# Batch-major DRAM layout for the two intermediate spectra of a long-convolution kernel

### What does this kernel compute?

```python
v_fft = jnp.fft.rfft(v, n=n, axis=1)
output = v
for i in range(ORDER):
    h_fft = jnp.fft.rfft(coefs[:, :, i], n=n, axis=0)
    conv = jnp.fft.irfft(v_fft * h_fft[None], n=n, axis=1)[:, :L, :]
    output = x_branches[i] * conv
return output @ out_w + out_b
...
x = x + hyena(_layernorm(x))
x = x + ffn(_layernorm(x))
```

### Which lines change?

The DRAM tensors `spec1` and `spec3` had the row first and the batch inside (`[row, batch, channel]`); now the batch is first (`[batch, row, channel]`). The filter's spectrum loses its own tensor `spec_f` and becomes a ninth batch of `spec1`. In `front` one DMA stores both halves of four tiles, where there were two. In `middle` one DMA loads a group's nine pieces, where there were two, and the semaphores' counts follow. Matmuls, products and the order of the stages are as before.

```diff
--- before.py
+++ after.py
@@ -164,9 +164,8 @@
                          out_w, out_b, w_ad, b_ad, ids, weights, consts, out):
     ctx = ExitStack()
 
-    spec1 = nc.dram_tensor("spec1", [ROWS * N2, B, C], F32, kind="Internal").ap()
-    spec_f = nc.dram_tensor("spec_f", [ROWS * N2, C], F32, kind="Internal").ap()
-    spec3 = nc.dram_tensor("spec3", [ROWS * N2, B, C], F32, kind="Internal").ap()
+    spec1 = nc.dram_tensor("spec1", [GB, ROWS * N2, C], F32, kind="Internal").ap()
+    spec3 = nc.dram_tensor("spec3", [B, ROWS * N2, C], F32, kind="Internal").ap()
     gate_d = nc.dram_tensor("gate_d", [B, Q, P, SUB * C], F32, kind="Internal").ap()
     first_v = nc.dram_tensor("first_v", [B, C], F32, kind="Internal").ap()
     edge_f = nc.dram_tensor("edge_f", [2, P, T * C], F32, kind="Internal").ap()
@@ -300,7 +299,7 @@
                     sp.wait_ge(e1_done, t + 1)
                     sp.dma_start(edge_rows(1, t), e1[:, t % 3]).then_inc(e1_stored[t % 3], 16)
                     sp.wait_ge(s1_out, t + 1)
-                    sp.dma_start(spec_f.rearrange("(r h t) c -> t r h c", h=2, t=T)[t], s1o[:, t % 2]).then_inc(s1_stored[t % 2], 16)
+                    sp.dma_start(spec1[B].rearrange("(r h t) c -> t r h c", h=2, t=T)[t], s1o[:, t % 2]).then_inc(s1_stored[t % 2], 16)
                     if t in (3, 6):
 
                         kt = 2 + (3, 6).index(t)
@@ -611,9 +610,8 @@
                         return
                     slot = (t // SUB) % 2
                     sp.wait_ge(s_out, tile_no(b, t) + 1)
-                    rows = spec1.rearrange("(r h t) b c -> b h r t c", h=2, t=T)[b]
-                    for h in range(2):
-                        sp.dma_start(rows[h, :, t - SUB + 1:t + 1, :], s1o[:, slot, h]).then_inc(s_stored[slot], 16)
+                    sp.dma_start(spec1[b].rearrange("(r h t) c -> r h t c", h=2, t=T)[:, :, t - SUB + 1:t + 1, :],
+                                 s1o[:, slot]).then_inc(s_stored[slot], 16)
 
                 def store_gate(b, t):
                     if t % SUB != SUB - 1:
@@ -633,7 +631,7 @@
                 pipelined(sp, B, T, [(load_x, 0), (save_v0, 5), (load_adapter, 6), (store_gate, 8), (store, 9), (store_mix, 11)])
                 sp.wait_ge(ad_stored, 32)
                 for slot in range(2):
-                    sp.wait_ge(s_stored[slot], 32 * B * Q // 2)
+                    sp.wait_ge(s_stored[slot], 16 * B * Q // 2)
                     sp.wait_ge(g_stored[slot], 16 * B * Q // 2)
                 sp.wait_ge(v0_out, 16 * B)
 
@@ -667,7 +665,7 @@
                     act.wait_ge(s_ps, tile_no(b, t) + 1)
                     if t % SUB == 0 and old(b, t, 2 * SUB):
 
-                        act.wait_ge(s_stored[slot], 32 * (b * (Q // 2) + t // (2 * SUB)))
+                        act.wait_ge(s_stored[slot], 16 * (b * (Q // 2) + t // (2 * SUB)))
                     act.activation(s1o[:, slot, :, t % SUB], psS[t % 2][:], ACT.Copy).then_inc(s_out, 1)
 
                 def s_pair(b, t):
@@ -886,9 +884,10 @@
 
             def rows_of(spec_dram, g):
 
+                by_group = spec_dram.rearrange("b (g p) c -> g p b c", p=P)
                 if isinstance(g, int):
-                    return spec_dram[g * P:(g + 1) * P]
-                return spec_dram[bass.ds(g * P, P)]
+                    return by_group[g]
+                return by_group[bass.ds(g, 1)].rearrange("g p b c -> (g p) b c")
 
             @block.sync
             def _(sp):
@@ -901,14 +900,12 @@
                     if at_first(i, s):
 
                         for k, piece in enumerate(PIECES):
-                            src = rows_of(spec1, 0)[:, piece] if k else rows_of(spec_f, 0).rearrange("p (b c) -> p b c", b=1)
-                            sp.dma_start(xin[:, par, piece], src).then_inc(first_in[k], 16)
+                            sp.dma_start(xin[:, par, piece], rows_of(spec1, 0)[:, piece]).then_inc(first_in[k], 16)
                         return
                     if not at_first(i, s, 2):
 
                         sp.wait_ge(a_ps, (group(i, s) - 1) * PAIRS)
-                    sp.dma_start(xin[:, par, B], rows_of(spec_f, group(i, s))).then_inc(x_in[par], 16)
-                    sp.dma_start(xin[:, par, 0:B], rows_of(spec1, group(i, s))).then_inc(x_in[par], 16)
+                    sp.dma_start(xin[:, par], rows_of(spec1, group(i, s))).then_inc(x_in[par], 16)
 
                 def load_consts(i, s):
 
@@ -940,7 +937,7 @@
                         if first:
                             pe.wait_ge(first_in[0], 16)
                         else:
-                            pe.wait_ge(x_in[par], 32 * (i + par))
+                            pe.wait_ge(x_in[par], 16 * (i + par))
                             pe.wait_ge(m_done, 2 * (g * PAIRS - 1))
                     elif k == 1:
                         if not first:
@@ -1146,7 +1143,7 @@
                 def load_conv(b, t):
                     if old(b, t, 2):
                         sp.wait_ge(c_ps, no(b, t) - 1)
-                    sp.dma_start(fin[:, t % 2], spec3.rearrange("(r h t) b c -> b t r h c", h=2, t=T)[b, t]).then_inc(f_in[t % 2], 16)
+                    sp.dma_start(fin[:, t % 2], spec3[b].rearrange("(r h t) c -> t r h c", h=2, t=T)[t]).then_inc(f_in[t % 2], 16)
 
                 def load_gate(b, t):
                     if old(b, t, 2):
```

### Where does the old version spend its time?

The page is one execution under the profiler, slowest core; times in us unless marked ns, Lnnn a source line. Parts: engine busy times, 40 slices in busy tenths (PEclk is TensorE's granted clock), DMA queues, the critical chain, the costliest instruction groups (busy, mean ns, idle before and its releaser), DMA issues. The chain is left out here.

```text
span 2454.8 us, 39728 instructions
## 1 busy us (share of the span) xinstructions
PE 2342.7 (95%) x12804; PEld 1591.2 (65%) x12804; DVE 1553.1 (63%) x2188; ACT 843.6 (34%) x1151; POOL 914.7 (37%) x1189
## 2 busy tenths in 40 slices
PE   7679999999999999789999979999999999999998
PEld 2257777777777777534444426777777777777776
DVE  5744444343434444257777767888888888888886
ACT  3334444444444444234444432222222222222222
POOL 2322222222222222100000016666666666666664
PEclk9779999999999999889999989999999999999999
DMA  5534545455445545589999987655555555555553
GB/s 183 207 105 138 185 163 175 158 167 196 137 160 170 191 141 210 196 322 357 358 360 359 359 298 235 213 176 173 173 171 171 171 173 174 174 172 173 175 176 96
DMA packets 180517, 496.60 MB, mean 202 GB/s; under 512 B 19419, under 2 KB 19740, under 8 KB 159332
## 3 DMA queue, kind: packets, MB, share of 16 engines
q1 hardware_dynamic: 150756, 395.10, 49.3%
q10 hardware_dynamic: 29696, 100.68, 10.6%
HBM read 276.27 MB, written 219.43 MB: 202 GB/s over the span
## 5 line engine op out<-in xcount | busy, mean ns | idle before, releaser
L1055 DVE TENSOR_TENSOR m_m<-m_psA,m_spec 128x1024 f32<-128x1024 f32 x256 | 295.3, 1215 | 132.2 <-PE m_psA L960 128.8
L1215 ACT ACTIVATE b_z<-b_y,b_shift,b_rstd 128x512 f32<-128x512 f32 x128 | 104.5, 816 | 715.4 <-POOL b_shift L1182 705.6
L709 POOL TENSOR_TENSOR vl<-v,vh 128x512 fp32r<-128x512 f32 x128 | 165.6, 1294 | 389.6 <-ACT vh L663 389.6
L977 PE MATMUL m_psW<-m_m,mats 64*64 64x512 f32 x2048 | 249.3, 592 | 0.0
L960 PE MATMUL m_psA<-m_xin,mats 64*64 64x512 f32 x1536 | 203.8, 601 | 31.1 <-DMA m_xin<-spec_f 13.6
L181 PE MATMUL b_psF<-wfh,b_zh 128*128 128x512 f32 x512 | 214.6, 419 | 3.5 <-DVE b_zl L1318 3.5
L181 PE MATMUL psV<-wvh,nth 128*128 128x512 f32 x512 | 213.6, 417 | 0.6 <-DVE ntl L791 0.6
L181 PE MATMUL b_psO<-woh,b_oh 128*128 128x512 f32 x512 | 211.8, 414 | 0.0
L810 DVE TENSOR_TENSOR gto<-psG,bgr 128x512 f32<-128x512 f32 x128 | 87.7, 685 | 195.3 <-PE psG L183 195.1
L182 PE MATMUL psV<-wvl,nth 128*128 128x512 f32 x512 | 201.1, 393 | 0.0
L183 PE MATMUL b_psO<-woh,b_ol 128*128 128x512 f32 x512 | 200.9, 392 | 0.0
(11 more groups left out here) (122 smaller groups left out, 4551.7 us busy)
## 6 DMA issues: line engine op xcount, KB each, us to landing
spec<-fs1o SPq DMA_DIRECT2D x64, 1024.0 KB, 8.9
spec<-m_wo ACTq DMA_DIRECT2D x64, 1024.0 KB, 8.3
b_fin<-spec SPq DMA_DIRECT2D x128, 512.0 KB, 3.9
m_xin<-spec SPq DMA_DIRECT2D x31, 2048.0 KB, 11.8
xg<-in_L_attn_x_dram SPq DMA_DIRECT2D x64, 512.0 KB, 6.2
gate_d<-gto SPq DMA_DIRECT2D x32, 1024.0 KB, 3.9
b_gin<-gate_d SPq DMA_DIRECT2D x128, 256.0 KB, 3.6
b_xin<-in_L_attn_x_dram SPq DMA_DIRECT2D x256, 128.0 KB, 3.3
```

The costliest lines, as they stand in the source:

```text
L709: pool.tensor_tensor(vl[:, t % 2], v[:, t % 2], vh[:, t % 2].bitcast(F32), ALU.subtract).then_inc(v_lo, 1)
L977: mm = pe.matmul(psW[pair % 2][half[slot], q, :], ws[slot][half[q]], m[half[q], pair % RM, part, slot, :], start=part == 0, stop=part == 1)
L1055: dve.tensor_tensor(m[:, (k - 2) % RM, part], psA[k % RA][:], spec[:, par, part], ALU.mult).then_inc(m_done, 1)
L1215: act.activation(z[:, t % 2], y[:, t % 2], ACT.Identity, bias=shift[:, t % 2:t % 2 + 1], scale=rstd[:, t % 2:t % 2 + 1]).then_inc(z_done, 1)
```

### How long did it take before?

| | |
|---|---|
| median of 3 executions | 2453.66 us (2449.72 to 2456.84) |
| profiled execution | 2456.84 us, its span 2454.8 us |
| PE busy | 2342.7 us (95% of the span) |
| DVE, ACT, POOL busy | 1553.1, 843.6, 914.7 us |
| DMA | 180517 packets, 496.60 MB, mean 202 GB/s |
| of these, under 2 KB and under 8 KB (cumulative) | 19740 and 159332 packets |
| middle stage: stores `spec<-m_wo` | 64 of 1024 KB, 8.3 us from issue to landing |
| front stage: stores `spec<-fs1o` | 64 of 1024 KB, 8.9 us from issue to landing |
| back stage: loads `b_fin<-spec` | 128 of 512 KB, 3.9 us from issue to landing |

### Faster or slower?

The edit cost 0.68% of the run time.

The changed kernel takes 2470.43 us (median of 4, 2469.3 to 2475.01) against 2452.68 us (median of 4): ratio 1.0068 with a 95% interval of 1.0053 to 1.0085, 17.8 us slower.

What follows compares the result with a forecast made beforehand. The prediction took the middle stage as bound by PE and DMA nearly alike, with the DMA rate at 2 KB pieces deciding: 13.9 us a group, +1.6 x 32 = +51 us on 2453.7, so 2505 us, range 2458 to 2595 us.

Steps and rivals of the forecast that it cites:

- the group of the middle stage: Middle stage: each group was forecast to take 13.9 us against 12.3, +1.6 us for each of 32 groups, +51 us.
- Where the change acts: Mainly the middle stage, on both DMA sides; nothing counted for the front and back stages.
- the larger packets of the front's stores: Front stage: stores go from 2 KB to 8 KB pieces and empty the engines sooner; PE never waits there, so nothing counted.
- The rate of 2 KB pieces: Middle stage: 4.46 MB a group in 2 KB pieces needs 14.3 or about 17.3 us by two readings; 13.9 us taken.
- a burst in the front stage: Front stage: 2 KB stores fill the engines at 254 and 262 GB/s, giving about 17.3 us a middle group, +160 us.
- rate over share in the back stage: Back stage: 175 GB/s at share 0.56 means 312 GB/s at full share, giving 14.3 us a middle group, +64 us.
- What sets a group's time: Middle stage: PE and DMA limits nearly coincide, a load lands 11.8 us after issue; the rate at 2 KB decides.
- the merged filter load: Middle stage: merging the filter load into the other removes one short issue, which nothing waited for; no gain counted.
- The counter-case: Middle stage: 2 KB pieces reach 356 GB/s as before, PE still ends last in each group, 2452 us; chance of same 0.14.

### Why was the prediction wrong?

The sign was right, the size wasn't: 2505 us was forecast, 51 us over before, with a range of 2458 to 2595 us; measured were 2470.4 us, 17.8 us over. The term at fault is the group of the middle stage: 1.6 us more were forecast for each, 0.63 us more were measured.

**The main cause.** Each group of the middle stage loads its rows into one of two buffers, and in the changed kernel a load has 13.7 us from its issue to its first use when nothing waits. After the change a row of a load is nine pieces of 2 KB that lie exactly 8 MB apart. From 2 to 4 us after the issue of a load the DMA engines move 219 GB/s where they moved 351 before (medians of 24 and 26 loads), and the load lands after 14.7 us. So the first matmul waits for it, in 21 of the 24 groups loaded between 1080 and 1400 us, and 27 groups take 13.05 us each instead of 12.42: 17 of the 17.8 us. With 4 KB more between the batches, and nothing else changed, the load landed after 12.6 us and the kernel took 2452.1 us against 2451.5 before. What is left of the lateness, 12.6 against the 11.8 us of before, stays within the 13.7.

In this case the Trainium skill, in "DMA: Bandwidth & Descriptors", section "Latency and other measured facts", states that DMA copies slow down where the row pitch in HBM is a large power of two (103 GB/s at 4 MiB and 8 MiB from one partition's row to the next) and that 4 KB more on a pitch of 4 MiB brings back the full rate (214 GB/s). The two runs here agree in kind: exactly 8 MB gave a landing of 14.7 us, 8 MB + 4 KB gave 12.6, with the pitch here between the pieces of one partition's row. The page calls the reason, aliasing of HBM channels, an inference, and no run here shows it either.

**Where the change acts: right.** The prediction put the whole effect into the middle stage, through its DMA, and none into front and back. The middle stage took 17.9 us more, the front stage none, the back stage 1.0 us less. That the larger packets of the front's stores bring nothing there held too.

**The rate of 2 KB pieces: wrong, and the step that failed.** The forecast of 13.9 us for a group was the bytes of a group (4.46 MB) over what the engines were thought to carry in 2 KB pieces: 312 GB/s by the back stage, 257 by a burst in the front stage. The 13.9 us stand for 321 GB/s, and the engines carry more. With the same pieces, and only the filter's piece loaded ahead and the wait for the data moved some 3 us later in a group, the stage ran at 357 GB/s and the kernel took 2446.5 us. With the batches 4 KB further apart it ran at 358. Each of the two readings had a fault of its own:

First, the 254 and 262 GB/s of the burst are not the rate of 2 KB pieces. The loads of `x`, with longer pieces, were issued 1.4 us ahead of the stores and went first. The DMA view of the three windows in turn, in the kernel before:

```profile
DMA packets 109, 0.76 MB, mean 254 GB/s; under 512 B 16, under 2 KB 16, under 8 KB 16
```

```profile
DMA packets 295, 0.79 MB, mean 262 GB/s; under 512 B 16, under 2 KB 16, under 8 KB 260
```

```profile
DMA packets 614, 1.22 MB, mean 408 GB/s; under 512 B 16, under 2 KB 16, under 8 KB 614
```

0.76 MB in 109 packets is 7 KB for one, and the second window holds both kinds; only the third, 1.22 MB in 614 packets, is the 2 KB stores alone, and they ran at 408 GB/s. The packets of a window tell whose rate it is.

Second, rate over share in the back stage (175 / 0.56) was taken as the rate of full engines everywhere. The prediction thought that small packets made this a little low. They don't: 12566 of the 96550 packets there are under 512 B, but each takes 9 ns, together under 1% of the engines' time. The two queues of the back stage before (q1 loads, q10 stores; packets, MB, share):

```profile
q1 hardware_dynamic: 76039, 138.42, 45.3%
q10 hardware_dynamic: 20480, 33.57, 10.3%
```

Over its 984 us that is 311 GB/s at full share for the loads and 331 for the stores, and four fifths of the bytes are loads. In the middle stage with the filter's piece loaded ahead, the same sum over 320 us gives 329 GB/s for the loads (60.15 MB at 57.2%) and 388 for the stores (54.12 MB at 43.6%), and about half of the bytes are stores. A share is time in packets, and the same 2 KB took a different time by direction and by stage. Why they took longer in the back stage, no run shows.

**What sets a group's time: half right.** The prediction saw that the load lands at 11.8 us of a 12.3 us group (12.4 by the distance of the loads), and then worked with the engines' capacity alone. What had to be compared was the landing with the time that two buffers give it. By that reading the loss is small: the load lands after 14.7 us, the first matmul starts 0.26 us later, and 13.7 us were free, so it is 1.2 us late; since a buffer is loaded once in two groups, that comes to about 0.6 us for a group, an estimate from these rows. Measured were 0.63. The prediction also counted nothing for the merged filter load, as nothing waited for the short issue that it removes. But the data's load stood behind that issue; merged, a load is issued 0.52 us sooner, and has 13.7 us and not 13.2. By the same estimate that took about 0.26 us off each group, some 8 us in all; no run measured it alone.

**The counter-case: nearly true.** The prediction's strongest way to no slowdown was that 2 KB pieces reach the rate of before, with PE ending last as before. With 4 KB more between the batches they did, at 358 GB/s, and the time was that of before. As the change stands, the loads land too late for it, and the stage runs at 341.

**Why half of the change costs more than all of it.** With only the load side changed (2 KB load pieces, 8 KB store pieces) the kernel took 2488.2 us, and with only the store side 2448.8 us; the sum of the two differences is 31 us (+35.3 and -4.0, the latter within what its interval calls no difference), the whole change costs 17.8. While both queues have work they share the engines. In one window of 2 us in which both are at work, in the kernel with only the load side changed, and in the changed one (q1 is the loads, q10 the stores):

```profile
q10 hardware_dynamic: 75, 0.53, 63.0%
q1 hardware_dynamic: 139, 0.28, 36.5%
```

```profile
q10 hardware_dynamic: 208, 0.43, 54.6%
q1 hardware_dynamic: 194, 0.39, 50.5%
```

Beside 8 KB pieces the loads get 0.28 of 0.81 MB, beside 2 KB pieces 0.39 of 0.82 MB. These are single windows. Over the stretch of 1080 to 1400 us the stores landed after 8.3 us with only the load side changed and after 9.9 us with both, and the latest load after 16.8 and 15.8 us. By changing the stores too, the change took back part of what it cost the loads. Without any pitch of 8 MB such pieces lose too: in the kernel before, with load rows of eight separate 2 KB pieces 256 bytes apart and stores of 8 KB, the kernel took 2484.0 us. The Trainium skill, in "DMA: Bandwidth & Descriptors", section "Queues, rings and completion order", states that each engine goes round its queues and changes from one to the next after a whole packet, which there means a group of descriptors, typically 9 to 17. The shares agree in kind: longer pieces, larger part. The queues don't take turns piece by piece, since the first of the two windows has 139 load packets to 75 store packets.

What stays open: how the lateness divides between the pitch and the size where both change, as no kernel with padded batches and 8 KB stores was run; and why the kernel with the filter's piece loaded ahead was even 6 us quicker than the one before. Its trace places that in the start of the middle stage, beside the loads of constants (from the issue of the second group's load to that of the fifth 46.6 us against 51.8), and no run took it apart.

### What carries over to other kernels?

Where DMA engines look full, ask two things and not one: do the bytes fit into the period, and does each load land within the time that its buffers leave between issue and first use. A layout that cuts rows into pieces a large power of two apart (8 MB here) is to be tried with a few KB of padding before it is judged. A load that has little time to spare is at risk when its pieces are smaller than those of the stores beside it (2 KB beside 8 KB cost 33 and 35 us here). Where a load is late, it can be split and its parts waited for one by one, as late as each is used.

### What did the runs show of the hardware?

- 2 KB pieces are not slow in themselves: stores ran at 408 GB/s, and a mix of loads and stores at 357 to 358 GB/s over 320 us, as much as 16 KB and 8 KB pieces (355).
- Pieces exactly 8 MB apart delay the landing of a load of 2.25 MB by about 2.1 us against pieces 8 MB + 4 KB apart (14.7 against 12.6).
- The same 2 KB pieces filled the engines at different rates: in the middle stage 329 GB/s at full share for loads and 388 for stores, in the back stage 311 and 331.
- The pieces of one queue change the landing on another: the same 2 MB load in 16 KB rows landed after 9.1 us beside 2 KB stores and after 11.8 us beside 8 KB stores.
- Fewer packets can be slower: 34166 packets in 320 us went with 2488 us, 54434 with 2470 us and 57143 with 2452 us.
